# Normalizing and routing three more input items in the first step of a batched macaron layer, with a detour by way of DRAM

### Which function is being tuned?

```python
x = L0_attn_hidden_states                      # (8, 256, 256)
x = x + 0.5 * ffn(layernorm(x))
x = x + attn(layernorm(x))                     # rmsnorm, Mamba scan of 16 states, rmsnorm, gated MLP
x = x + 0.5 * ffn(layernorm(x))

def ffn(x):                                    # 32 experts of 96, shared part of 192
    scores = sigmoid(x @ gate_w)
    topk_w, topk_i = top_k(scores, 6)
    topk_w = topk_w / (sum(topk_w) + 1e-20)
    combine = sum(one_hot(topk_i, 32) * topk_w[..., None], axis=1)
    g = einsum('td,edf->tef', x, wg)
    u = einsum('td,edf->tef', x, wu)
    routed = einsum('tef,efd,te->td', silu(g) * u, wd, combine)
    return routed + (silu(x @ sg) * (x @ su)) @ sd
```

### Which lines change?

Step 0 now norms and routes five items in the order 4, 5, 6, 3, 2. Items 4, 5 and 6 are written to DRAM as soon as they are routed (`park`: xc, 256 KB, and c3, 48 KB), and their slot's next norm waits for that. They are read back (`unpark`) into the slot's buffers early in step 1 (items 4 and 5) and step 2 (item 6), after `hx` and `rt2` of that step have read them; the next `hx` and `rt2` wait for the transfer. Nothing is normed in steps 1 and 2 of the inputs any more. Item 7 stays in step 4.

```diff
-NORMS_OF = {"f1": ("ln1", "ln2a"), "f2": ("ln2", "ln1b")}
+NORMS_OF = {"f1": ("in0", "in2", "in4", "in6", "in7", "ln2a"), "f2": ("ln2", "in1", "in3", "in5")}
...
-NORMED_IN = {-1: (0, 1), 0: (2, 3), 1: (4, 5), 2: (6,), 4: (7,)}
+SLOT = {0: "f1", 1: "f2", 2: "f1", 3: "f2", 4: "f1", 5: "f2", 6: "f1", 7: "f1"}
+NORMED_IN = {-1: (0, 1), 0: (4, 5, 6, 3, 2), 4: (7,)}
+PARKED = {1: (4, 5), 2: (6,)}
...
-    ln1 = norm("ln1") + routing("f1") if t in NORMED_IN else []
-    fetches += [("load", 0)] if ln1 else []
-    if t in NORMED_IN and len(NORMED_IN[t]) > 1:
-        ln1 = ln1[:2] + [("load", 1)] + ln1[2:] + norm("ln1b") + routing("f2")
+    ln1, inputs = [], NORMED_IN.get(t, ())
+    for i, item in enumerate(inputs):
+        each = norm(f"in{item}") + routing(SLOT[item], (item,))
+        ln1 += each[:2] + [("load", x) for x in inputs[i + 1:i + 2]] + each[2:]
+        ln1 += [("park", item)] if t == 0 and item >= 4 else []
+    fetches += [("load", x) for x in inputs[:1]]
+    unparks = [("unpark", x) for x in PARKED.get(t, ())]
...
     if not mlp:
-        out = fetches + hand + merge(ff[:-TAIL], light, weight) + ahead + ff[-TAIL:]
+        out = fetches + hand + unparks + merge(ff[:-TAIL], light, weight) + ahead + ff[-TAIL:]
...
-        out = hand + heavy[:6] + keep + fetches + merge(heavy[6:-TAIL], light, weight) + heavy[-TAIL:]
+        out = hand + heavy[:6] + keep + fetches + unparks + merge(heavy[6:-TAIL], light, weight) + heavy[-TAIL:]
...
+                if it[0] == "park":
+                    slot = SLOT[it[1]]
+                    sp.wait_ge(sem["routing"], s.count("routing", it, 0))
+                    sp.dma_start(xc_parked[it[1]], xc[slot][:]).then_inc(sem[f"parked_{slot}"], 16)
+                    sp.dma_start(c3_parked[it[1]], c3[slot][:]).then_inc(sem[f"parked_{slot}"], 16)
+                if it[0] == "unpark":
+                    slot = SLOT[it[1]]
+                    sp.wait_ge(sem[f"parked_{slot}"], s.prior(f"parked_{slot}"))
+                    sp.wait_ge(sem["x_split"], s.count("x_split", ("hx", slot), 1))
+                    sp.wait_ge(sem["comb_ready"], s.count("comb_ready", ("rt2", slot), 1))
+                    sp.dma_start(xc[slot][:], xc_parked[it[1]]).then_inc(sem[f"unparked_{slot}"], 16)
+                    sp.dma_start(c3[slot][:], c3_parked[it[1]]).then_inc(sem[f"unparked_{slot}"], 16)
...
+                    if (least := s.prior(f"unparked_{it[1]}")) is not None:
+                        pe.wait_ge(sem[f"unparked_{it[1]}"], least)
...
+                    if (least := s.prior(f"unparked_{it[1]}")) is not None:
+                        dve.wait_ge(sem[f"unparked_{it[1]}"], least)
...
+                    if src is xin and (least := s.count(f"parked_{SLOT[int(it[1][2:])]}", it, 0)) is not None:
+                        dve.wait_ge(sem[f"parked_{SLOT[int(it[1][2:])]}"], least)
```

More of the change, by code:

```diff
@@ L60 @@
 ROUTE = (2, 3, 1, 3, 2, 2, 2, 4)
-NORMS_OF = {"f1": ("ln1", "ln2a"), "f2": ("ln2", "ln1b")}
+NORMS_OF = {"f1": ("in0", "in2", "in4", "in6", "in7", "ln2a"), "f2": ("ln2", "in1", "in3", "in5")}
 GROWS = {
     "load": {"x_loaded": 16},
+    **{f"{way}_{slot}": {f"{way}ed_{slot}": 32} for way in ("park", "unpark") for slot in ("f1", "f2")},
     "store": {"x2_free": 16},
@@ L146, in kind_of @@
         return f"{item[0][:2]}{item[1] % MSLOTS}"
+    if item[0] in ("park", "unpark"):
+        return f"{item[0]}_{SLOT[item[1]]}"
     if item[0] == "sl":
@@ L260, in items_of @@
     if t < 0:
-        ln1 = norm("ln1")
-        return [("load", 0)] + ln1[:2] + [("load", 1)] + ln1[2:] + norm("ln1b")
+        first, then = norm("in0"), norm("in1")
+        return [("load", 0)] + first[:2] + [("load", 1)] + first[2:] + then
     mamba, mlp = 0 <= t - 1 < BATCH, 0 <= t - 2 < BATCH
@@ L283, in items_of @@
     if t == 0:
-        early = [it for call in ("f1", "f2") for it in routing(call, ("early",)) + [("rt2", call)]]
+        early = [it for call in ("f1", "f2") for it in routing(call, (int(call == "f2"),)) + [("rt2", call)]]
         at = ff.index(("cmb", "ff", 0))
@@ L575, in macaron_kernel @@
         parts = sb("parts", [P, PARTS, 2, SEQ], BF16)
+        xc_parked = nc.dram_tensor("xc_parked", [BATCH, P, KC, SEQ], F32, kind="Internal").ap()
+        c3_parked = nc.dram_tensor("c3_parked", [BATCH, P, TT, PARTS * EXPERTS], BF16, kind="Internal").ap()
         x1_kept = nc.dram_tensor("x1_kept", [BATCH, P, KC, SEQ], F32, kind="Internal").ap()
@@ L691, in do @@
                 if it[0] == "load":
-                    if it[1]:
-                        sp.wait_ge(sem["centered"], s.count("centered", ("nc", "ln1"), 1))
-                    elif (least := s.prior("centered")) is not None:
+                    if (least := s.count("centered", it, 0)) is not None:
                         sp.wait_ge(sem["centered"], least)
-                    sp.dma_start(xin[:], d["x"][NORMED_IN[s.t()][it[1]]]).then_inc(sem["x_loaded"], 16)
-                    if s.n == 0 and it[1] == 0:
+                    sp.dma_start(xin[:], d["x"][it[1]]).then_inc(sem["x_loaded"], 16)
+                    if it[1] == 0:
                         for name, t in (("w_router", w_router), ("vecs", vecs), ("lnw", lnw),
@@ L892, in do @@
                 elif kind_of(it) == "n1c":
[L893 to L896, removed]
+                    src = {"lnA": x1, "lnO": x1, "ln2": x2, "ln2a": x2}.get(it[1], xin)
+                    if src is xin:
+                        pe.wait_ge(sem["x_loaded"], s.count("x_loaded", ("load", int(it[1][2:])), 16))
                     elif it[1] == "lnA":
@@ L1229, in do @@
                 elif kind == "nc":
-                    src, dst = {"ln1": (xin, xc["f1"]), "ln1b": (xin, xc["f2"]), "lnA": (x1, hn_next), "lnO": (x1, hn_next),
-                                "ln2": (x2, xc["f2"]), "ln2a": (x2, xc["f1"])}[it[1]]
+                    src, dst = {"lnA": (x1, hn_next), "lnO": (x1, hn_next), "ln2": (x2, xc["f2"]),
+                                "ln2a": (x2, xc["f1"])}.get(it[1]) or (xin, xc[SLOT[int(it[1][2:])]])
+                    if src is xin and (least := s.count(f"parked_{SLOT[int(it[1][2:])]}", it, 0)) is not None:
+                        dve.wait_ge(sem[f"parked_{SLOT[int(it[1][2:])]}"], least)
                     if it[1] in ("lnA", "lnO"):
```

### What does the profiler show before the change?

The page is one execution under the profiler, slowest core; times in us unless marked ns, Lnnn a source line. Parts: engine busy times, 40 slices in busy tenths (PEclk is TensorE's granted clock), DMA queues, the critical chain, the costliest instruction groups (busy, mean ns, idle before and its releaser), DMA issues. The chain is left out here.

```text
span 1781.4 us, 22496 instructions
## 1 busy us (share of the span) xinstructions
PE 1551.8 (87%) x7088; PEld 1165.3 (65%) x7088; DVE 1265.5 (71%) x2067; ACT 843.5 (47%) x1692; POOL 988.8 (56%) x1048
## 2 busy tenths in 40 slices
PE   5998887887899889888998799879987998889979
PEld 4665554546566567666776677667765776667868
DVE  4553587876868788968797879778977787777321
ACT  4443454543555346535553466346634564444323
POOL 1663354654767457636665566447644666458525
PEclk9999999999999999999999999999998999889989
DMA  4565221123323232423232333233322333233434
GB/s 161 205 217 192 75 95 50 63 77 103 133 90 113 97 121 92 138 88 116 95 126 96 98 115 128 89 104 116 126 95 73 124 114 113 80 112 131 133 100 149
DMA packets 73430, 202.35 MB, mean 114 GB/s; under 512 B 10049, under 2 KB 22561, under 8 KB 72929
## 3 DMA queue, kind: packets, MB, share of 16 engines
q1 hardware_dynamic: 65120, 175.75, 29.6%
q0 software_dynamic: 8192, 25.17, 4.6%
HBM read 175.46 MB, written 25.43 MB: 113 GB/s over the span
## 5 line engine op out<-in xcount | busy, mean ns | idle before, releaser
L1478 POOL TENSOR_TENSOR ring<-ring 128x512 f32<-128x512 f32 x192 | 256.9, 1338 | 378.9 <-DVE ring L1358 378.6
L808 PE MATMUL gub<-x_hi,wr 128*128 128x384 f32 (+2 forms) x1040 | 428.9, 412 | 29.1 <-DVE hid L1175 22.4
L889 PE MATMUL acc<-hid,w_down 128*128 128x384 f32 (+2 forms) x1040 | 408.1, 516 | 15.6 <-POOL hid L1457 15.5
L1457 POOL TENSOR_TENSOR hid<-hid,u_sb 128x384 f32<-128x384 f32 (+2 forms) x260 | 292.0, 1123 | 182.2 <-ACT u_sb L1041 168.0
L810 PE MATMUL gub<-x_hi,wr 128*128 128x384 f32 (+2 forms) x1040 | 370.0, 356 | 0.0
L809 PE MATMUL gub<-x_lo,wr 128*128 128x384 f32 (+2 forms) x1040 | 369.8, 356 | 0.0
L1352 DVE TENSOR_TENSOR_SCAN ring<-decays,side 128x512 f32<-128x512 f32 x256 | 310.4, 1213 | 40.1 <-ACT decays L1139 37.3
L1051 ACT ACTIVATE hid<-gub 128x384 f32<-128x384 f32 (+2 forms) x324 | 156.6, 483 | 365.9 <-PE gub L850 189.5
L1041 ACT ACTIVATE u_sb<-gub 128x384 f32<-128x384 f32 (+2 forms) x260 | 132.2, 508 | 336.6 <-PE gub L810 336.5
L1465 POOL TENSOR_TENSOR hid<-hid,weight 128x384 f32<-128x384 f32 (+2 forms) x240 | 267.6, 1116 | 29.6 <-ACT weight L1031 15.0
L889 PEld LDWEIGHTS acc<-hid,w_down 128*128 128x128 f32 x1040 | 185.7, 192 | 110.9 <-issue 41.8
(11 more groups left out here) (117 smaller groups left out, 1856.8 us busy)
## 6 DMA issues: line engine op xcount, KB each, us to landing
wr<-w_halves SPq DMA_DIRECT2D x234, 512.0 KB, 3.3
wm_gu<-in_w_mlp POOLq DMA_DIRECT2D x64, 256.0 KB, 3.1
w_halves<-wr SPq DMA_DIRECT2D x26, 512.0 KB, 3.2
wm_down<-in_w_mlp POOLq DMA_DIRECT2D x64, 128.0 KB, 2.7
w_raw<-in_w_gu SPq DMA_DIRECT2D x26, 256.0 KB, 3.7
rows<-parts SPq DMA_DIRECT2D x16, 384.0 KB, 2.3
cst<-rows SPq DMA_DIRECT2D x48, 128.0 KB, 2.5
xin<-in_x SPq DMA_DIRECT2D x8, 256.0 KB, 3.0
```

The costliest lines, as they stand in the source:

```text
L808: mm(out, w[:, 0, half, k, :], x_hi[:, k, a:b], start=(k == 0), stop=False)
L889: last = mm(acc[k][:, a:b], w, h[:, a:b], start=(c == 0), stop=(c == (MLP_CHUNKS if mlp else FFN_CHUNKS) - 1))
L1457: nc.gpsimd.tensor_tensor(h, h, u_sb[c % USLOTS][:, a:b], ALU.mult).then_inc(sem["hidden"], 1)
L1478: add(ysum, ysum, ring[:, ring_at(it)], ALU.add).then_inc(sem["y_sum"], 1)
```

### How long did it take before?

| | |
|---|---|
| median of 3 runs | 1781.56 us (1778.46 to 1782.3) |
| profiled execution, its own time | 1783.27 us |
| its span | 1781.4 us |
| busy in the span: PE / DVE / ACT / POOL | 1551.8 / 1265.5 / 843.5 / 988.8 us |
| granted clock of PE, mean | 0.958 |
| first `x` residual write (end of step 0) | 159.5 us |
| first `x_stage` residual write (end of step 1) | 401.9 us |
| VectorE, norm + routing of one item, 230 to 400 us | 1.6 + 7.6 = 9.2 us |
| VectorE, norm + routing of one item, 25 to 158 us | 1.9 + 5.5 = 7.4 us |
| PE, norm + routing of one item, in either stretch | 3.4 us |
| VectorE waiting for `rstd` before the norm's last product, 230 to 400 us | 4.7 us in 2 |

### Faster or slower?

The kernel now needs 1.0% more time.

The kernel became slower: 1797.92 us, the median of 5 runs (1793.91 to 1802.48), against 1780.62 us for the kernel before, run beside it (1775.76 to 1782.3). The ratio is 1.0101, with a 95% interval from 1.0076 to 1.0126. The profiled execution has a span of 1799.6 us; at 1802.48 us it is the slowest of the five, so single step lengths are to be read with some us of scatter.

The account below looks back on a forecast made before the run. PE was taken to bound step 0 and VectorE's queue to pace step 1, with both near full in step 2. The terms +12 - 13 - 5 = -6 us gave 1775.5 us, range 1766 to 1787 us.

Parts of the forecast that it names:

- Step 0, +12 us: Step 0 takes on norm and routing of three more items: 10 us of PE work plus 2 us of waiting.
- PE's own work, 3 x 3.4 = 10 us: In step 0 PE has no gap, so each of three moved items adds its 3.4 us of PE time.
- For waiting 2 us: In step 0, weight splits queue behind 22 us more VectorE work and parks sit in the transfer queue: 2 us.
- The parks in the transfer queue: In step 0, named with VectorE's added work as a reason for the 2 us on top of PE's work.
- Step 1, -13 us: Step 1, paced by VectorE's queue, loses two items: 13 us saved, between PE's share of 6.8 and the full 23.
- Step 2, -5 us: Step 2, PE and VectorE both near full, loses one item: 5 us saved, between PE's 3.4 and VectorE's 9.2.
- The reads back cost nothing: Reading the parked items back in steps 1 and 2 has most of a step to land: 0 us.
- The rival of the forecast: Steps 1 and 2 give back only 10 us, step 0 grows 17: 1788 us; slower overall had chance 0.25.

Follow-up runs that it names:

- the kernel with both edits: The changed kernel with parks and loads three chunks later in step 0's queue and longer merge lengths of nc and nm for items 2 to 6: 1780.25 us.

### Why was the prediction wrong?

The forecast was 0.3% faster, 1775.5 us, from +12 us in step 0, -13 in step 1 and -5 in step 2. It came out 1.0% slower, 1797.92 against 1780.62 us.

**The main cause** is that in step 0 PE has to wait for the norms that it had passed without waiting before. Five norms and routings are merged into the list of expert matmuls where two had been, so that too little expert work stands between a norm's second matmul and the routing's matmul: in the middle of the step PE had 8.5 us of work from the start of one to the start of the other before, and 4.1 us after. Between them ScalarE must load a table (1.28 us), take Ln (0.47), load another (1.28) and take Exp (0.42), and VectorE must multiply (0.69), 4.1 us that start only when the second matmul has ended, and up to 5.3 us where other work came between. PE takes its list in order and stood 12.5 us in seven gaps after 60 us of the step, 11.7 of them ahead of matmuls of norms and routings, where before it had no gap between 60 us and the step's end; after the longest gap it ran 6.7 us at a granted clock of 0.54. Step 0 grew by 26.8 us. Of that some 21 us are the gaps (12.5 us) and the lower clock behind them (by an estimate 9 us: a mean of 0.93 over the 126.3 us from 60 us to the step's end). With nothing but more room for that chain in the merge the kernel took 1783.93 us, 14 us less, and with the transfers also out of the queue's way 1780.25 us, ratio 0.999 [0.9973, 1.0007] to the kernel before; step 0 was then only 5.9 us longer.

**Step 0, +12 us: the step that failed.** The sum had two terms.
- PE's own work, 3 x 3.4 = 10 us, was too large. Busy times of matmuls overlap: at full clock an item's first norm matmuls start 0.67 to 0.87 us ahead of what follows, the second 0.67 to 0.97, the routing's 0.81 to 0.89, so one item takes 2.2 to 2.7 us of PE's time and not 3.4, three take 7 to 8. With the gaps removed step 0 grew by 5.9 us.
- For waiting 2 us were put in, with VectorE's queue and the parks as the reason. Measured is 26.8 - 5.9 = 21 us in the profiles, and 17.7 us between the medians of the change and of the kernel with both edits. The direction was seen and the size was not, because the term was thought of as load (22 us more on an engine that is half idle) when the cost is latency: how much work the in-order engine has between a request and its use. That distance follows from the lengths in the merge, shared out over 23 chunks whatever the number of items, and shrinks as items are added.

**The parks in the transfer queue** (the writes of routed items to DRAM) were named as a small cost. They are a real one but only the second: the queue ran up to three chunks ahead of VectorE, and each park, waiting for the routing, stopped it (50.3 us of waiting at three parks in the change), so the next raw weights were issued when they were already due and ScalarE waited 8.2 us in three waits. With the parks and the loads of the next x three chunks later in the queue the kernel took 1792.4 us; with parks and reads back left out, so that it computes with another item's data, 1792.66. The two times agree though only one moves the bytes, so bandwidth is not it. Moved later on top of more room for the norms, they were worth another 3.7 us. And with more room alone ScalarE waited as long for raw weights (7.9 us from 60 to 160 us, 7.2 in the change) at 14 us less in all.

**Step 1, -13 us: right in size.** The 13 was chosen between 6.8 and 23 us, so that it came this close is in part luck. The step fell by 12.1 us in the change and by 14 to 18 us in the kernels with a further edit. VectorE's busy time there fell from 177.8 to 163.4 us, 14.4 and not the 18.4 of the sum. That fits the reading that VectorE paces this step, which no run tests.

**Step 2, -5 us: not shown.** The change's profile gives 0.7 us; with item 6 put back into step 2 that step took 208.1 us against 203.5, which would be 4.6. But steps 2 and 3 together took 383.4 us before and 385.4 after, so the 5 us may be worth nothing.

**The reads back cost nothing**, as forecast, in so far as the kernels with and without them have step 1 within 0.2 us (227.4 with parks and loads moved later, 227.6 without parks and reads back) and 1792.4 and 1792.66 us in all.

**The rival of the forecast** (five norms crowd VectorE and ScalarE, step 0 +17 us, 1788 us) came nearest, with the right step and sign. Crowding is half of the mechanism: what cost the time was PE's waiting for the norm's chain, not that those engines were full (VectorE was busy 15.67 us from 90 to 120 us, against 15.15 before). It had the gain of steps 1 and 2 too small by 3 us and the growth of step 0 by 10.

**What stays open.** Steps 3 to 9 hold the same items in the same order in both kernels and took 4 us more in the change's profile; in the other profiles of changed kernels they were 3 to 11 us longer than before. The granted clock is lower in some of those steps (0.97 against 0.98 in step 3). No run tells why. It is also why the kernel with both edits, 13 us ahead by the end of step 2 in its profile (593.0 against 606.1 us), ends only 9 us ahead there. That the medians differ by 1.6 us alone has another reason: its profiled execution, 1774.18 us, was 6 us faster than its median. So even with its waits mended, moving the three items gained nothing that can be told from zero.

### What carries over to other kernels?

Work moved under a full in-order engine is priced by distance, not only by busy time: for each result that the engine itself needs back, compare the chain of the other engines (here two table loads, two activations, one product) with what the engine has in its list in between, at the new density. If a merge spreads items evenly, adding items shortens that distance for the old ones too. A wait put into a queue that prefetches ends its lead: place a transfer where its wait is already met.

### What did the runs show of the hardware?

A gap of 4.0 us of PE cost more than itself: 512-column matmuls started 0.43 us apart instead of 0.23 in the next 6.7 us, at a granted clock of 0.54. A gap of 2.12 us was followed by 5.5 us at 0.51, while one of 1.7 us at 165 us was followed by 1.00:

```profile
107.00:112.50 5.50, 5.47 (x17) 4.72 (x18) 1.28 (x3) 1.12 (x3) 0.22 (x1) 0.51 0.97 343
165.00:171.00 6.00, 5.88 (x26) 4.39 (x27) 2.79 (x4) 1.94 (x4) 2.57 (x2) 1.00 0.36 87
```

The length of the gap alone does not decide it: with parks and loads later, a gap of the same 2.12 us ahead of the same matmul was followed by full clock.

```profile
103.50:109.00 5.50, 5.50 (x25) 4.06 (x26) 3.02 (x8) 1.94 (x4) 2.21 (x2) 1.00 0.42 143
```

Ln followed by Exp cost two table loads of 1.28 us in each norm (five and five of them in step 0 after), and the first activation started 0.02 us after its load. The Trainium skill (ScalarE: Activation LUTs, What ACT_TABLE_LOAD costs) gives 1283 ns for the load, which the trace bears out, and a drain of about 1380 ns beside it, which the rows of this case do not show: the load at 72.82 begins 0.02 us after the activation before it ends.
